# A linear-attention and gated feed-forward layer on eight cores: the buffer of weight block 15, two early query transposes, and the order of the vector engine's pair sums

**Trace summary.** The page is one execution under the profiler, slowest core; times in us unless marked ns, Lnnn a source line. Parts: engine busy times, 40 slices in busy tenths (PEclk is TensorE's granted clock), DMA queues, the critical chain, the costliest instruction groups (busy, mean ns, idle before and its releaser), DMA issues.

```text
span 1429.1 us, 21333 instructions; the slowest of 8 cores (1422.0 to 1429.1 us)
## 1 busy us (share of the span) xinstructions
PE 1381.6 (97%) x6434; PEld 630.5 (44%) x6564; DVE 1053.4 (74%) x1402; ACT 478.9 (34%) x725; POOL 572.1 (40%) x442
## 2 busy tenths in 40 slices
PE   6999989869999999999999999999999999999998
PEld 2444434434444444444444444444444444444443
DVE  2756887767778989766789886768998675777533
ACT  4425546433335554000454500035551002455200
POOL 3716764655017677100555520035553002444200
PEclk9999999989999999999999999999999999999999
DMA  9977998665796885793575357445543742444111
GB/s 295 323 241 230 301 299 272 218 192 170 222 303 198 281 249 185 218 220 97 168 234 161 135 162 193 143 152 165 170 167 129 192 133 104 173 154 152 48 68 67
DMA packets 133648, 270.89 MB, mean 190 GB/s; under 512 B 74912, under 2 KB 74912, under 8 KB 133408
## 3 DMA queue, kind: packets, MB, share of 16 engines
q1 hardware_dynamic: 125472, 239.11, 54.7%
q10 hardware_dynamic: 8064, 30.41, 6.0%
HBM read 195.04 MB, written 57.67 MB: 177 GB/s over the span
## 4 chain that ended last, share of the span: by engine, by line
PE 92%; DMA 3%; DVE 2%; issue 1%; ACT 0%; SPq 0%; ACTq 0%; POOL 0%; DVEq 0%; POOLq 0%
PE ps L706 39%; PE ps L740 22%; PE ps L631 19%; PE ps L697 8%; PE ps L760 2%; DMA q_fm<-q_ld 1%; PE ps L658 1%; PE ps L794 1%; DMA w_stage<-wk 1%; PE ps L751 1%; DMA wst<-wgi 1%; PE ps L681 0%; DMA out<-outb 0%; DVE texp L904 0%; ACT texp L1267 0%
## 5 line engine op out<-in xcount | busy, mean ns | idle before, releaser
L706 PE MATMUL ps<-ln1T,ring_a 128*128 128x512 bf16 x992 | 239.0, 380 | 1.7
L1349 ACT ACTIVATE snap_g<-ps 128x512 f32<-128x512 f32 x144 | 85.8, 597 | 409.7 <-PE ps L706 407.3
L1520 POOL TENSOR_TENSOR stats<-stats,consts 128x1 f32<-128x1 f32 x64 | 36.3, 568 | 438.7 <-DVE stats L982 429.6
L706 PE MATMUL ps<-ln_sum,ring_a 128*128 128x512 bf16 x762 | 186.5, 379 | 3.1 <-ACT snap_g L1349 0.9
L740 PE MATMUL ps<-wd_sb,h_a 128*128 128x512 bf16 x731 | 164.8, 379 | 0.7
L740 PE MATMUL ps<-wd_sb,h_b 128*128 128x512 bf16 x727 | 164.6, 380 | 0.9
L706 PEld LDWEIGHTS ps<-ln1T,ring_a 128*128 128x128 bf16 x1024 | 100.0, 98 | 121.0 <-issue 1.3
L706 PE MATMUL ps<-ln1T,ring_b 128*128 128x512 bf16 x512 | 121.0, 380 | 0.0
L706 PEld LDWEIGHTS ps<-ln_sum,ring_a 128*128 128x128 bf16 x768 | 73.7, 98 | 97.5 <-issue 12.6
L1511 POOL TENSOR_TENSOR snap_g<-snap_g 128x512 f32<-128x512 f32 x48 | 60.8, 1267 | 138.7 <-ACT snap_g L1349 138.7
L1349 ACT ACTIVATE snap_u<-ps 128x512 f32<-128x512 f32 x144 | 83.6, 597 | 96.7 <-PE ps L706 50.3
(11 more groups left out here) (131 smaller groups left out, 2124.6 us busy)
## 6 DMA issues: line engine op xcount, KB each, us to landing
ring_a<-scr_gu SPq DMA_DIRECT2D x64, 896.0 KB, 5.2
ring_b<-scr_gu SPq DMA_DIRECT2D x32, 896.0 KB, 4.9
x_f<-x SPq DMA_DIRECT2D x32, 512.0 KB, 4.7
out<-outb SPq DMA_DIRECT2D x31, 512.0 KB, 2.9
wst<-wgi SPq DMA_DIRECT2D x24, 512.0 KB, 7.7
wst_w<-wdi SPq DMA_DIRECT2D x24, 512.0 KB, 7.2
xt_stage<-xt SPq DMA_DIRECT2D x18, 512.0 KB, 10.7
scr_q<-q_stage ACTq DMA_DIRECT2D x32, 256.0 KB, 6.0
```

The source lines that it names most:

```text
L706: mm = e.matmul(out, ring(n)[:, W_PART[i], j * 128:(j + 1) * 128], ln_operand(i, j), start=(j == 0 and not add), stop=(j == 3), skip_group ...
L1349: e.activation(snaps(b)[:, i, :], bank, AF.Copy).then_inc(act_snap, 1)
L1520: e.tensor_tensor(st[:, 15:16], st[:, 14:15], consts[:, 1:2], ALU.pow).then_inc(pool_rstd, 1)
```

**Starting point.**

| what | value |
|---|---|
| time, median of 3 | 1433.76 us (1433.17 to 1434.41) |
| profiled execution, its own time | 1430.68 us |
| its span on the slowest core (core 4) | 1429.1 us |
| TensorE (PE) busy | 1381.6 us, 97% of the span |
| VectorE (DVE) busy | 1053.4 us, 74% |
| ScalarE (ACT) busy | 478.9 us, 34% |
| GpSimd (POOL) busy | 572.1 us, 40% |
| chain of waits that ended last | PE 92%, DMA 3%, DVE 2%, issue 1% |
| PE idle before L658, waiting for ACT v_tm | 11.1 us, once |
| PE idle before L631, waiting for DVE k_tm | 7.6 us, twice |
| slab loads wst<-wgi, issue to landing | median 7.7 us |

**Computes.**

```
q, k = elu(x @ Wq.T) + 1, elu(x @ Wk.T) + 1      # 16 heads of 64
v    = x @ Wv.T
KV   = einsum('bshd,bshe->bhde', k, v)
out  = einsum('bshd,bhde->bshe', q, KV) / (einsum('bshd,bhd->bsh', q, k.sum(1)) + 1e-6)
x    = layernorm(x + out @ Wo.T)
gate, up = x @ (w_gate/127).T, x @ (w_up/127).T  # int32 weights, 3072 hidden
h    = silu(gate) * up
x    = layernorm(x + h @ (w_down/127).T)
```

**Patch.** The third buffer changes place three pairs earlier; the 24 places are packed a little closer; two of the four transposes into `q_fm` go from the start of t = 6 to the sixth group of t = 5 (the sixth tile); VectorE's pair sums that fall behind the second to fourth key group of a tile come after the fourth; the store of a block comes one place later. The wait for the last cast from `xt_stage` moves with `NWB_C`, from pair 20 to pair 17.

```diff
-NWB_C = 18
+NWB_C = 15
-PAIR_AT = tuple(1 + (47 * k) // 20 for k in range(24))
+PAIR_AT = tuple(1 + (46 * k) // 20 for k in range(24))
 # sync_program
-                for g in {6: (0, 1, 2, 3)}.get(t, ()):
-                    transpose_q(g)
-                    load_q(g + CPT)
+                if t == 6:
+                    for g in (2, 3):
+                        transpose_q(g)
+                        load_q(g + CPT)
                 for n in range(12 if t <= TPS else 8):
                     k = pair_at(t, n, 1)
                     if k is not None and k + 2 < NBLK:
                         load_pair(k + 2)
...
+                    if t == TPS + 1 and n == 5:
+                        for g in (0, 1):
+                            transpose_q(g)
+                            load_q(g + CPT)
 # vector_program
             for t in range(2, NT):
                 for c in range(CPT):
                     k_fin(t, c)
-                    pair_sums(pair_at(t, c, 2))
+                    for n in {0: (0,), 3: (1, 2, 3)}.get(c, ()):
+                        pair_sums(pair_at(t, n, 2))
 # scalar_program
             def pair_casts(t, n):
-                k = pair_at(t, n, 4)
+                k = pair_at(t, n, 5)
                 if k is not None:
                     e.wait_ge(pool_pair, k + 1)
                     e.wait_ge(dve_pair, k + 1)
                     e.dma_start(scr_gu[k], ...)
```

**Forecast.** TensorE was taken to bound the kernel. Gains of 11 us (long gap), 4.8 (sums) and 4 (slow matmuls), less 3 for new waits, made 17 us: 1416.5 us forecast, range 1411.5 to 1423.5.

**Effect.** About level: a run takes 0.40% less time than it did.

| what | before | after |
|---|---|---|
| time, median of 17 runs | 1434.59 us | 1432.06 us |
| ratio to the kernel before, 95% interval | 1 | 0.9960 (0.9944 to 0.9975) |
| mean span of the eight cores, undisturbed runs | 1428.6 us | 1420.5 us |
| span of the slowest core, mean of undisturbed runs | 1432.8 us | 1427.7 us |

The kernel is faster by 0.4%, about 5.7 us (0.0040 x 1434). The ratio and the two spans leave out runs in which the cores of one die were slowed down as a whole, up to 1684 us before and 1697 us after; the spans before come from another 17 runs of that kernel. The changed kernel's other times spread from 1421.7 to 1434.2 us; the profiled execution took 1422.57 us, near the lower end. The mean core gained 8.1 us, the slowest, which is the time, 5.1: the cores lie further apart than before.

The account below looks back on a forecast made before the run.

Parts of the forecast that it names:

- The larger gain, 13 us from the gap of tile 6: Tile 6: TensorE's 11.06 us wait for ScalarE's values goes, plus 2 us of slow matmuls behind it.
- with two transposes a tile earlier the queue is held for about half of that 18.2 us at a time: SyncE's queue before tile 6: splitting the four transposes lets slab loads land about when needed, removing TensorE's 11 us gap.
- The term of the sums: Tiles 4 and 5: pair sums moved behind the fourth key shorten TensorE's two key waits by 2.4 us each, 4.8 together.
- The 4 us for slow matmuls: Matmuls behind TensorE's gaps: 2 us back behind tile 6's long gap, 2 us for tiles 4 and 5 together.
- The allowance of 3 us for new waits: Deferred sums delay the last casts of x; loads of pairs 19 to 21 run close behind the transposes: 3 us lost.
- the strongest way to a slower kernel: Tiles 5 and 6: ScalarE blocks at pair 17's casts and a late slab, ending about 1438 us; slower 0.04.

**Why the prediction was wrong.**

The prediction was 1416.5 us (1411.5 to 1423.5), 17 us under the kernel before; measured were 1432.06 us, a ratio of 0.9960, 5.7 us. The direction was right, the size three times too large.

**The main cause of what was measured.** The gain is, in the main, the order of VectorE's pair sums. Moved behind the fourth key group, they no longer delay the key on which TensorE's value groups in tiles 4 and 5 wait; 7.4 us of waits for k_tm per core went to zero. With this one part made alone, in two tiles, the kernel took 1424.23 us, 0.9943 of its time before, at least as much as the whole change gave. With everything but this part it took 1431.11 us, 0.9979 (0.9968 to 0.9989), and waited 3.6 us for keys, since the closer places alone move some of the sums. The larger gain, 13 us from the gap of tile 6 (11 us and 2 us of slow matmuls behind it), did not come, because the split of the transposes did not free the queue of slab loads: with all four transposes back at the start of tile 6 the changed kernel took 1429.44 us, the same within its interval (0.9964 beside 0.9960).

**The step that failed: "with two transposes a tile earlier the queue is held for about half of that 18.2 us at a time".** These 18.2 us are the time for which the four transposes kept the next slab load from going out; with half of it at a time the slabs were to land about when they are needed, and TensorE's gap of 11 us was to go. The prediction took a transpose's length, some 4.5 us with its reload, as a property of the transpose. But before, nothing had been issued in the queue for 13 us when the first one was, and it took 3.1 to 3.3 us. At their new places the first and the third transpose are issued 1.0 to 2.7 us after the first of two slab loads, a megabyte, in the same queue: they took 7.6 to 8.2 and 5.2 to 7.4 us, on core 5 8.14 and 11.42 us. SyncE, which waits for each before it issues the reload, was held for 12.7 and 18.5 us there, 31 us instead of 18; on the other cores it was 24 to 26 us. The slabs in the queue are not all of it: with all four transposes back at the start of tile 6 only the first follows slabs, and they held the queue for 24.6 to 25.1 us, with the DMA engines 0.95 busy (core 1) instead of 0.65 (before, core 4). How much each of the two adds was not separated. The slabs of pair 21 went out at 290 to 300 us, and TensorE's gap was still 4.3 to 9.0 us (5.7 us in the mean of the cores, 9.5 us before). With the same transposes but the reloads issued behind the slab loads, these slabs went out 10.6 us sooner in the mean of the cores, the gap fell to 3.1 us and the ratio to 0.9932 (0.9917 to 0.9947). The queue's hold made about half of the gap that was left.

The Trainium skill, "DMA: Bandwidth & Descriptors", section "Queues, rings and completion order", says that on each DMA engine the descriptors of one issuing queue are consumed in ring order, with no promise that they finish in it. By that a transpose stands behind the slabs issued ahead of it; the trace agrees, with 8.14 us behind slabs and 3.15 us without; the load of the DMA engines alone does not make this, since the next transpose, with no slab just ahead, took 3.44 us with these engines 0.84 busy.

**The term of the sums was right and too small.** Its mechanism is confirmed: predicted were 2.4 us for each of the two small gaps with remainders of 1.1 and 1.7 us, but both gaps, 7.2 to 7.6 us together on every core, went away whole. The 2.4 us are the sums themselves. The rest, on the cores shown, is VectorE's step ahead of the fourth key: it took 2.34 us in both tiles before (core 4) and, issued sooner, 0.98 and 0.73 us after (core 5), while the same step took 0.42 us with GpSimd idle (from 197.12 us, before). In tile 4 it ended each time 0.3 us after the operation that GpSimd had in hand (207.44 and 207.15 us before, 204.70 and 204.42 us after), so it seems to be held by GpSimd; no run tested that alone. The fourth key ends at 206.04 us, and TensorE starts the value group that needs it at 206.18 us without a wait.

**The 4 us for slow matmuls came in part.** Behind the waits for k_tm they are gone with the waits. Behind the new gap in tile 4 sixteen matmuls again take 5.30 us, and behind that of tile 6 sixteen take 4.75 us, instead of 3.62 us.

**The allowance of 3 us for new waits was too small.** In tile 4 TensorE now waits 2.3 to 4.5 us on seven of eight cores for values that ScalarE holds back while it stands at a slab. That slab landed at about 217.8 us in the kernel before (core 4) and 215.5 us after (core 5); the wait for k_tm ahead of it had hidden it. The DMA engines are 0.94 or more busy from 200 to 220 us on every core of both kernels, so time won ahead of this slab is partly spent on waiting for it. With the first fifteen pairs at their old places the waits in tile 4 fell to 1.1 us in the mean, waits of 3.2 us came up in tile 5, and the time stayed (0.9967). A second new wait, for VectorE's queries (q_stage) at about 190 us, took 0.2 to 3.4 us, 1.5 us in the mean.

**The time is the slowest of eight cores.** The mean core gained 8.1 us, the slowest 5.1. In the mean of the profiled cores the waits come to 6.7 us of this: 7.4 us for keys and 3.8 us in tile 6 are gone, 3.0 us in tile 4 and 1.5 us at 190 us are new. The waits for keys, an affair of engines, were alike on every core (7.2 to 7.6 us); the waits for slabs that took their place depend on when a transfer lands and differ by core and by run. The prediction read one core and took its gain for that of all.

**What held:** no new wait of more than 1.0 us comes up for TensorE behind tile 7, and the strongest way to a slower kernel did not come: ScalarE's wait for the last cast of x is at most 2.0 us.

**Still open:** why slabs issued within 0.6 us of each other landed at 290.7 us on one core and at 302.2 us on another when the reloads were moved. With the DMA engines busy throughout on both, a limit outside the core's own queue is a guess that no run tested. Nor is it settled what the later stores do in tile 4: with these stores and the first places as before the ratio was 0.9952 (0.9928 to 0.9977).

**What to carry to other kernels.**

A transfer's time to landing, read where its queue was idle, is not its time behind a megabyte of other loads: before moving it, look at what the queue has just been given, and count what the issuing engine waits for behind it. Waits in a row hide each other; removing the first is worth only what the next one, often a transfer on a full DMA, leaves over. Where the time is the slowest of several cores, trade waits that are alike on all cores against waits on transfers with care, since the latter's spread is paid in full.

**What the runs showed of the hardware.**

- A transpose of 128x1024 bf16 within SBUF took 3.1 to 3.3 us with nothing issued in its queue for 13 us, 3.3 to 6.1 us right behind a reload of 256 KB, and 5.2 to 8.2 us (once 11.4 us) when issued 1.0 to 2.7 us after the first of two slab loads of 512 KB, in the kernels before and after. The issue itself took 1.3 us in the first case, 1.2 to 3.1 us in the second, and 3.1 to 3.6 us right behind the slabs; two issues in a row took up to 11.94 us with the reloads moved.
- VectorE's step on 128x1024 bf16 ahead of a key took 0.42 us with GpSimd idle and 2.34 us beside a sum of GpSimd, ending 0.3 us after it.
- With the reloads moved, all eight cores had their DMA engines 0.95 or more busy from 280 to 305 us in the profiled execution; the even cores moved 302 to 314 GB/s in that stretch, the odd ones 215 to 259, and the waits for values that were left in tile 6 stood on the odd cores alone.
